# The similarity product merged into the second attention layer's linear passes, with a new order on all engines

### What is the reference?

```python
u = einsum('bnh,bmh->bnm', hidden, hidden) / sqrt(128)
delta = softmax(u) * adj
att = delta / (delta.sum(axis=2, keepdims=True) + 1e-10)
h_left, h_self, h_right = hidden @ Wl.T + bl, hidden @ Ws.T + bs, hidden @ Wr.T + br
ctx = upper(att) @ h_left + diag(att) @ h_self + lower(att) @ h_right
out = relu(ln_w * layernorm(ctx) + ln_b)
```

### Which lines change?

`H2T`, its copy and `sim` go. Two new tiles hold, for each pair of graphs, state | left, self and right weights | state, in 5 x 128 columns (`H2WH` high, `H2WL` low). GpSimd copies the weights in once. One product of 512 columns with the state as stationary operand then gives similarity and the three linear outputs, in one full bank for each graph. The exponential and the mask work on halves (`simA`, `simB`, `deA`, `deB`), in the banks of `hl`, and the bias passes come behind the exponential. The order of operations in a step changes on all engines; in the lists below, what stood in the step of `d` may now stand one step on as `e`. At the head, constants run ahead of the first group, the big row of biases is loaded last, and the splitting of the weights comes behind the first group's `u0e` (ScalarE) and `bn1` (VectorE).

```diff
-        H2T = sb("H2T", [G, N])
-        H2H = sb("H2H", [G, N], F32R)
-        H2L = sb("H2L", [G, N], F32R)
+        H2WH = sb("H2WH", [2, 5 * D], F32R)
+        H2WL = sb("H2WL", [2, 5 * D], F32R)
...
+        def h2_of(t):
+            return t[:].rearrange("p q (b n) -> p q b n", n=N)[:, :, 0:5:4]
+        def pair_banks(half):
+            b = BANKS["hlB" if half else "hlA"]
+            return PS[:, b:b + 2, :].rearrange("p b n -> p (b n)")
+        def pair_sim(half):
+            return pair_banks(half).rearrange("p (b n) -> p b n", n=N)[:, 0:8:7]
...
 # TensorE
-            def sim(g):
-                if g.has(2):
-                    pe.wait_ge(v_mix, g.n - 1)
-                pe.wait_ge(a_h2T, g.n + 1)
-                products("sim", lambda j: H2T[:, j], lambda j: H2T[:, j]).then_inc(pe_sim, 1)
             def hl(g, half):
-                wh, wl = w("wlsr", 0, 3)
-                for j in (2 * half, 2 * half + 1):
-                    o = PS[:, BANKS["hlB" if half else "hlA"] + j % 2, 0:3 * D]
-                    mm(o, H2H[:, j], wh, start=True, stop=False)
-                    mm(o, H2H[:, j], wl, start=False, stop=False)
-                    last = mm(o, H2L[:, j], wh, start=False, stop=True)
+                for e in range(2):
+                    o = PS[:, BANKS["hlB" if half else "hlA"] + e, :]
+                    own = slice(4 * D * e, 4 * D * e + D)
+                    both = slice(D * e, D * e + 4 * D)
+                    mm(o, H2WH[:, half, own], H2WH[:, half, both], start=True, stop=False)
+                    mm(o, H2WH[:, half, own], H2WL[:, half, both], start=False, stop=False)
+                    last = mm(o, H2WL[:, half, own], H2WH[:, half, both], start=False, stop=True)
                 return last
...
             def gruH(g):
-                if g.has(1):
-                    pe.wait_ge(v_de, g.n)
                 if g.has(1):
                     pe.wait_ge(v_hleA, g.n)
+                    pe.wait_ge(v_deA, g.n)
...
             def h1T(g):
                 if g.has(2):
                     pe.wait_ge(v_hleB, g.n - 1)
+                    pe.wait_ge(v_de, g.n - 1)
...
 # ScalarE
-            def h2Te(g):
-                act.wait_ge(pe_h2T, g.n + 1)
-                aa(H2T[:], bank("h2T"), ACT.Copy).then_inc(a_h2T, 1)
...
+            def simA(g):
+                act.wait_ge(pe_hlA, g.n + 1)
+                sim_exp(g, 0).then_inc(a_simA, 1)
...
             def u0e(g):
                 act.wait_ge(pe_u0, g.n + 1)
                 aa(UT[:], bank("u0"), ACT.Copy).then_inc(a_u0, 1)
+                if g.first:
+                    high_parts(0, STAGES)
...
 # VectorE
             def hleA(g):
-                dve.wait_ge(pe_hlA, g.n + 1)
+                dve.wait_ge(a_simA, g.n + 1)
                 add_bias(0).then_inc(v_hleA, 1)
-            def de(g):
-                dve.wait_ge(a_sim, g.n + 1)
-                vv.tensor_tensor(DE[:], bank("sim"), ADJT[:, g.slot], ALU.mult).then_inc(v_de, 1)
+            def deA(g):
+                dve.wait_ge(a_simA, g.n + 1)
+                masked(g, 0).then_inc(v_deA, 1)
...
 # GpSimd
-            pool.wait_ge(consts_in, 48)
...
+            constants()
...
             def rs1(g):
-                if g.first:
-                    constants()
                 rstd(1, g).then_inc(p_rs[1], 1)
             def rs2(g):
+                if g.first:
+                    pool.wait_ge(split_lo, stages_of("wlsr"))
+                    for half in (0, 1):
+                        for t, part in zip((H2WH, H2WL), w("wlsr", 0, 3)):
+                            last = pp.tensor_copy(t[:, half, D:4 * D], part)
+                    last.then_inc(lsr_copied, 1)
                 rstd(2, g).then_inc(p_rs[2], 1)
```

More of the change, by code:

```diff
@@ L212, in build @@
         out_stored = [sem(f"out_stored{s}") for s in range(4)]
-        consts_in = sem("consts_in")
+        cols_in = sem("cols_in")
+        eye_in = sem("eye_in")
+        bias0_in = sem("bias0_in")
+        rows_in = sem("rows_in")
         weights_in = sem("weights_in")
@@ L218, in build @@
         consts_pool = sem("consts_pool")
+        lsr_copied = sem("lsr_copied")
         consts_ready = sem("consts_ready")
         (pe_conv1, pe_msg, pe_gruH, pe_gruN, pe_gruX, pe_h3T, pe_g3, pe_sT, pe_u0, pe_hg, pe_fhom,
-         pe_dist, pe_y0, pe_gruT, pe_nmp, pe_h2T, pe_h1T, pe_sim, pe_hlA, pe_hlB, pe_conv2, pe_m, pe_ctx) = [
+         pe_dist, pe_y0, pe_gruT, pe_nmp, pe_h2T, pe_h1T, pe_hlA, pe_hlB, pe_conv2, pe_m, pe_ctx) = [
             sem("pe_" + s) for s in
-            "conv1 msg gruH gruN gruX h3T g3 sT u0 hg fhom dist y0 gruT nmp h2T h1T sim hlA hlB conv2 m ctx".split()]
+            "conv1 msg gruH gruN gruX h3T g3 sT u0 hg fhom dist y0 gruT nmp h2T h1T hlA hlB conv2 m ctx".split()]
         (a_hp, a_u0, a_xh1, a_h1T, a_h1H, a_c1, a_c1H, a_m, a_msg, a_sT, a_exp, a_nmH, a_xcH, a_r,
-         a_q2, a_z, a_nn, a_xh2, a_h2T, a_h2H, a_sim, a_ch, a_xh3, a_hn3, a_h3H, a_g3, a_fh, a_gate,
+         a_q2, a_z, a_nn, a_xh2, a_h2H, a_simA, a_simB, a_ch, a_xh3, a_hn3, a_h3H, a_g3, a_fh, a_gate,
          a_ex) = [sem("a_" + s) for s in
-                  ("hp u0 xh1 h1T h1H c1 c1H m msg sT exp nmH xcH r q2 z nn xh2 h2T h2H sim ch xh3 hn3 "
+                  ("hp u0 xh1 h1T h1H c1 c1H m msg sT exp nmH xcH r q2 z nn xh2 h2H simA simB ch xh3 hn3 "
                    "h3H g3 fh gate ex").split()]
         (v_sum, v_zd, v_deg, v_x1, v_c1L, v_msgp, v_s, v_slr, v_nmL, v_xm, v_xc, v_xcL, v_rq, v_ni,
-         v_dh01, v_dh, v_x2, v_hleA, v_hleB, v_de, v_diag, v_cc, v_den0, v_den, v_x3, v_h3L, v_mix01,
+         v_dh01, v_dh, v_x2, v_hleA, v_hleB, v_deA, v_de, v_diag, v_cc, v_den0, v_den, v_x3, v_h3L, v_mix01,
          v_mix, v_out0, v_out, v_h1L, v_at, v_h2L) = [sem("v_" + s) for s in
-                                  ("sum zd deg x1 c1L msgp s slr nmL xm xc xcL rq ni dh01 dh x2 hleA hleB de "
+                                  ("sum zd deg x1 c1L msgp s slr nmL xm xc xcL rq ni dh01 dh x2 hleA hleB deA de "
                                    "diag cc den0 den x3 h3L mix01 mix out0 out h1L at h2L").split()]
@@ L305, in _ @@
         def _(sp):
-            sp.dma_start(EYE[:], eye).then_inc(consts_in, 16)
-            sp.dma_start(COLV[:], cols).then_inc(consts_in, 16)
-            sp.dma_start(ROWV[:], rows.partition_broadcast(128)).then_inc(consts_in, 16)
+            sp.dma_start(COLV[:], cols).then_inc(cols_in, 16)
             def load(g):
@@ L326, in weights @@
             def weights():
+                sp.dma_start(EYE[:], eye).then_inc(eye_in, 16)
+                sp.dma_start(ROWV[:, 0:D], rows[0:D].partition_broadcast(128)).then_inc(bias0_in, 16)
                 sp.dma_start(W0[:], w0).then_inc(weights_in, 16)
@@ L329, in weights, with later_weights @@
                 sp.dma_start(THETA[:], theta).then_inc(weights_in, 16)
+            def later_weights():
+                sp.dma_start(ROWV[:, D:], rows[D:].partition_broadcast(128)).then_inc(rows_in, 16)
             def split_weights():
@@ L342, in one_step @@
                     load(group(0, 1, 0))
+                    later_weights()
                 elif g is not None and (not isinstance(turn, int) or turn * ROUND + step + 1 < GROUPS):
@@ L457, in adji @@
             def adji(g):
+                if g.first:
+                    pool.wait_ge(eye_in, 16)
                 pool.wait_ge(adjT_in[g.slot], (g.turn + 1) * 16)
@@ L470, in xb @@
             def xb(g):
+                if g.first:
+                    pool.wait_ge(bias0_in, 16)
                 pool.wait_ge(x_in[g.slot], (g.turn + 1) * 16)
@@ L492, in lnw @@
             def lnw(g):
+                if g.first:
+                    pool.wait_ge(rows_in, 16)
+                    small(pp.tensor_scalar(row_of("L2_gnn_ln_b"), row_of("L2_gnn_ln_b"), -1.0, None, ALU.add))
                 pool.wait_ge(a_ch, g.n + 1)
@@ L501, in one_step @@
                 a, b, c, d, e = (group(turn, step, lag) for lag in range(LAGS))
+                if b:
+                    xb(b)
+                if e:
+                    dl(e)
+                    di(e)
+                    hsd(e)
+                if c:
+                    cd(c)
+                if e:
+                    rs4(e)
+                if b:
+                    pw0(b)
+                if e:
+                    lnw(e)
+                if b:
+                    adji(b)
                 if d:
[L503 to L506, removed]
+                    rs2(d)
+                if e:
+                    lnb(e)
+                    rs3(e)
                 if b:
[L508 to L523, removed]
+                    rs1(b)
             schedule(one_step)
@@ L646, in xh2, with sim_exp, simB @@
                 affine(XH2, X2[:, p], RS[2][:, p], NR[2][:, p], ACT.Relu).then_inc(a_xh2, 1)
-            def h2Te(g):
-                act.wait_ge(pe_h2T, g.n + 1)
-                aa(H2T[:], bank("h2T"), ACT.Copy).then_inc(a_h2T, 1)
             def h2H(g):
```

(133 more changed lines are left out.)

22 lines of the change are left out of this document (5 added, 17 removed).

### What did one profiled run look like?

The page is one execution under the profiler, slowest core; times in us unless marked ns, Lnnn a source line. Parts: engine busy times, 40 slices in busy tenths (PEclk is TensorE's granted clock), DMA queues, the critical chain, the costliest instruction groups (busy, mean ns, idle before and its releaser), DMA issues.

```text
span 1138.2 us, 21726 instructions
## 1 busy us (share of the span) xinstructions
PE 1018.7 (90%) x7136; PEld 938.7 (82%) x7136; DVE 940.9 (83%) x3112; ACT 786.6 (69%) x1991; POOL 666.4 (59%) x1022
## 2 busy tenths in 40 slices
PE   1788999999999999999999999999999999999962
PEld 1677988889888888988888889888888988888852
DVE  4357988888898888888988888898888889888763
ACT  2455776877777777777777877777777777777653
POOL 6326656665666666666556665666666666656441
PEclk9988999999999999999999999999999999999986
DMA  6000110111111011111110111111011111100000
GB/s 189 29 20 1 29 34 6 39 37 39 38 38 38 7 32 38 39 38 38 39 32 8 37 39 39 38 38 38 5 34 38 38 39 38 38 19 11 10 10 18
DMA packets 69135, 37.97 MB, mean 33 GB/s; under 512 B 2336, under 2 KB 68384, under 8 KB 69024
## 3 DMA queue, kind: packets, MB, share of 16 engines
q1 hardware_dynamic: 69024, 36.59, 11.1%
HBM read 28.19 MB, written 8.39 MB: 32 GB/s over the span
## 4 chain that ended last, share of the span: by engine, by line
DVE 45%; PE 33%; POOL 12%; issue 4%; ACT 3%; DMA 1%; DVEq 0%; SPq 0%; POOLq 0%
PE banks L1075 8%; PE banks L1077 8%; PE banks L1076 8%; DVE ST L789 7%; POOL CH L498 3%; POOL CH L494 3%; POOL RS L421 3%; DVE X L826 3%; PE banks L1288 3%; PE banks L1289 2%; DVE HLR L935 2%; DVE MV L795 2%; DVE Q L909 2%; DVE banks L911 2%; ACT banks L633 2%
## 5 line engine op out<-in xcount | busy, mean ns | idle before, releaser
L1075 PE MATMUL banks<-SH,WHI 128*128 128x256 f32 x576 | 174.0, 302 | 17.4 <-DVE SL L839 17.4
L1077 PE MATMUL banks<-SH,WLO 128*128 128x256 f32 x576 | 166.4, 289 | 0.0
L1076 PE MATMUL banks<-SL,WHI 128*128 128x256 f32 x576 | 166.1, 288 | 0.0
L1075 PEld LDWEIGHTS banks<-SH,WHI 128*128 128x128 f32 x576 | 110.9, 193 | 24.4 <-issue 24.4
L419 POOL TENSOR_TENSOR VE<-MV,EPS 128x4 f32<-128x4 f32 x96 | 19.1, 199 | 174.4 <-DVE NM L797 174.4
L546 ACT ACTIVATE XH<-X,NR,RS 128x128 f32<-128x128 f32 x256 | 104.9, 482 | 14.8 <-POOL NR L423 14.7
L1076 PEld LDWEIGHTS banks<-SL,WHI 128*128 128x128 f32 x576 | 111.4, 193 | 0.0
L1077 PEld LDWEIGHTS banks<-SH,WLO 128*128 128x128 f32 x576 | 110.9, 193 | 0.0
L421 POOL TENSOR_TENSOR RS<-VE,MHALF 128x4 f32<-128x4 f32 x96 | 97.4, 1014 | 7.5
L1081 PE MATMUL banks<-EYE,XH 128*128 128x128 f32 x384 | 60.9, 282 | 44.7 <-ACT XH L546 25.5
L1081 PEld LDWEIGHTS banks<-EYE,XH 128*128 128x128 f32 x384 | 45.1, 142 | 59.8 <-DVE NML L884 28.1
(11 more groups left out here) (189 smaller groups left out, 3853.8 us busy)
## 6 DMA issues: line engine op xcount, KB each, us to landing
X<-in_x SPq DMA_DIRECT2D x32, 256.0 KB, 4.2
ADJ<-in_adj SPq DMA_DIRECT2D x32, 256.0 KB, 4.4
ADJT<-in_adjT SPq DMA_DIRECT2D x32, 256.0 KB, 3.1
out<-OUT SPq DMA_DIRECT2D x32, 256.0 KB, 3.4
ROWV<-in_rows SPq DMA_DIRECT2D x1, 513.5 KB, 5.7
X<-in_split_w SPq DMA_DIRECT2D x1, 512.0 KB, 6.2
WSTAGE<-in_split_w SPq DMA_DIRECT2D x1, 512.0 KB, 5.9
X3M<-in_split_w SPq DMA_DIRECT2D x1, 512.0 KB, 6.7
```

What stands on the lines that cost most here:

```text
L1075: mm(o, wh, hi, start=start, stop=False)
L1076: mm(o, wh, lo, start=False, stop=False)
L1077: return mm(o, wl, hi, start=False, stop=stop)
```

### What were the times without the change?

| what | before |
|---|---|
| median time, us | 1140.63 |
| time of the profiled execution, us | 1140.01 |
| its span, us | 1138.2 |
| busy, TensorE / VectorE / ScalarE / GpSimd, us | 1018.7 / 940.9 / 786.6 / 666.4 |
| busy from 400 to 700 us: TensorE / VectorE / ScalarE / GpSimd, us | 285.50 / 265.14 / 222.58 / 188.37 |
| first and last start of the copy to `H2T` (one for each group), us | 82.2 and 1095.0 |
| granted TensorE clock from 400 to 700 us | 1.00 |

### Faster or slower?

The kernel now needs 2.7% less time.

The changed kernel takes 1109.14 us (median of four runs, 1105.82 to 1111.21) against 1139.91 us for the kernel before in the same comparison: a ratio of 0.9725, with a 95% interval of 0.9713 to 0.9737. The profiled execution has a span of 1109.4 us, 28.8 us less than before.

A forecast was written before the change was run, and what follows sets the result against it. TensorE was taken to set the pace, busy 285.5 of 300 us, VectorE next. From 1140.6 us, 13 us of work, 32 us of waits and 3 us at the head came off: 1093 us, between 1074 and 1122.

The forecast's parts named there:

- 13 us of work: TensorE, each group: four similarity products out, twelve products widened to 512 columns; 0.41 us less, 13 us over 32 groups.
- 32 us of waits: TensorE's idle time, each group: about 1.0 of 1.66 us goes through earlier VectorE passes or reordered products; 32 us.
- 3 us at the head: Program start: GpSimd's constants run while input loads; the weights' splitting, moved behind the first group, fills part; 3 us gained.
- its prices: TensorE's second-layer products: 336 ns for 384 columns, 396 ns for 512; twelve widened products add 0.72 us a group.
- the three old waits: TensorE waits for low parts of aggregate and convolution input, and the bank-clearing bias pass: 6.1, 5.1, 3.7 us over nine groups.
- strongest way to the other side: ScalarE late with exponentials, gruH waiting about 1.4 us a group, old waits staying: 1170 us; chance of slower 0.08.

### Why was the prediction right, and which of its terms were off?

The direction was right and the time lay in the range: 1109.14 us, forecast 1093 us (1074 to 1122). The main cause of the outcome is that a step of the steady stretch fell from 32.88 to 31.61 us, 0.73 us of it idle time of TensorE and 0.52 us its work. The prediction had three terms, 13 us of work, 32 us of waits and 3 us at the head, 48 us together; the span fell by 28.8 us. The first two, 45 us together, came to 37.4 us; the head lost 4.0 us in place of gaining 3 us; and the end of the program, which the sum left out, lost 4.6 us.

**TensorE's work: forecast 0.41 us less for a group, measured 0.52 us.** The reason, four float32 similarity products against 128 more columns in twelve others, holds. But not all of the 0.52 us is the merge: with the new order alone, unmerged, TensorE's work fell from 31.29 to 31.14 us, and the merge then took 0.37 us more. The forecast took its prices from mean durations (336 and 396 ns), and the durations of neighbouring products overlap, so a price is better read from starts. In the merged kernel the twelve products of 512 columns run from 530.05 to 532.80 us, 229 ns each; unmerged, those of 384 columns run from 527.00 to 529.09 us, 174 ns each:

```profile
530.05 0.39 PE L1299 MATMUL banks<-H2WH 128*128 128x512 f32 x1
530.29 0.40 PE L1300 MATMUL banks<-H2WL,H2WH 128*128 128x512 f32 x1
...
532.80 0.60 PE L1129 MATMUL banks<-EYE,XH 128*128 128x128 f32 x4
```

```profile
524.05 1.13 PE L1119 MATMUL banks<-H2T 128*128 128x128 f32 x8
525.01 1.06 PE L1119 MATMUL banks<-AT,MSG 128*128 128x128 f32 x8
...
527.00 0.34 PE L1288 MATMUL banks<-WHI,H2H 128*128 128x384 f32 x1
...
529.09 0.60 PE L1113 MATMUL banks<-EYE,XH 128*128 128x128 f32 x4
```

The similarity took 525.01 - 524.05 = 0.96 us and the wider columns cost 12 x 55 ns = 0.66 us, so by starts the merge saves 0.30 us a group, where the busy times gave 0.37 us. The Trainium skill, "TensorE: Matmul & The Clock Gate", section "Back-to-back issue gap", gives for an isolated product at the full clock a gap that grows by 1/2.4 ns for each column, which makes an estimated 53 ns for 128 columns; the trace, with 55 ns at a granted clock of 1.00, agrees with that growth. For a stream of weight loads and products, as this one is, the same section states about 131 ns for each product of 512 columns; the trace has 229 ns, and the measurement decides.

**The waits: forecast 1.0 us less in a step, measured 0.73 us.** This is the term that was mis-sized among those in the step. That the new order removes the three old waits (for the low parts of the aggregate and of the convolution's input, and for the bias pass that clears a bank) was right: all 1.58 us went, and they went without the merge too. What would stay or come back was set too small: the forecast counted 1.66 us of old waits and left 0.66 us of idle time. It is 0.85 us, 0.45 us for the mask ahead of the product of the hidden state and 0.40 us ahead of the distance product. The second was not foreseen; it comes with the new order, as it is there without the merge too (10.6 us in 27 steps). The first of these was named, but its cause was not the late exponential. In one step of the kernel after, the first half's exponentials are done at 532.30 us, and VectorE comes to the bias pass at 533.08 us, behind its own output pass (ScalarE's line, then VectorE's):

```profile
532.12 0.18 ACT L691 ACTIVATION_READ_ACCUMULATOR banks<-banks 128x1 f32 x1
```

```profile
532.48 0.69 DVE L1054 SCALAR_TENSOR_TENSOR OUT<-FH,banks 128x512 f32<-128x512 f32 x1
533.08 0.95 DVE L974 TENSOR_TENSOR HLR<-banks,ROWV 128x768 f32<-128x768 f32 x1
533.95 0.74 DVE L979 TENSOR_TENSOR DE<-banks,ADJT 128x256 f32<-128x256 f32 x2
```

TensorE goes on at 534.62 us. Nor was this step an exception: from 120 to 1000 us VectorE waited for the exponentials once ahead of its 56 bias passes, for 0.5 us. With the part of the hidden product that writes these banks put last of its three, the wait was gone and the kernel took 1095.57 us.

**The head: forecast 3 us gained, measured 4.0 us lost up to the first copy of L2's state.** GpSimd's constants moved into the time in which the input loads, and the splitting of the weights moved behind the first group. The step that failed is that the splitting would only fill part of the gap that the constants left. It runs at just the time when GpSimd needs 0.2 us for the first group's variance, and that addition took 5.73 us; with the splitting held back until GpSimd was done, it took 0.20 us. The Trainium skill, "SBUF — State Buffer", section "Who interferes with whom", says that a VectorE instruction with two SBUF inputs contends with a GpSimd instruction that reads SBUF; both the 5.73 us and the 0.20 us agree. With the splitting held back the first copy of L2's state came at 81.3 us, against 86.2 us in the kernel after, 83.6 us with the old head put back and 82.2 us before the change. So in these traces the new head without the collision gains 2.3 us on the old one, near the 3 us of the forecast, and the collision costs 4.9 us. In the time none of this is clear of noise: 1106.55 us with the splitting held back and 1108.17 us with the whole old head put back, against 1109.14 us (1105.82 to 1111.21).

**The end: not in the sum, 4.6 us lost.** From the start of the last copy of the state to the start of the mask, 1099.03 - 1094.96 = 4.07 us passed before the change and 1068.50 - 1061.58 = 6.92 us after it. The chains of before and after (start us, us, what):

```profile
1094.96 0.61 ACT H2T L650
1095.70 2.06 PE banks L1087 x8
1097.79 1.22 ACT banks L661 x8
1099.03 0.70 DVE DE L949
```

```profile
1061.58 0.61 ACT H2WH L685
1062.20 0.70 DVE H2WL L887
1062.95 0.80 PE banks L1299
1063.75 0.43 PE banks L1300
...
1067.82 0.66 ACT banks L691 x4
1068.50 0.43 DVE DE L979
```

The last similarity now stands behind the low part and twelve wide products. TensorE had no product from 1055 to 1060 us, and from 1063.7 to 1066.7 us the granted clock is 0.50, the lower of its two levels (1.2 GHz): there the products take 0.43 us each, and the twelve take 4.87 us, against 2.75 us in the steady stretch at 1.00. Before the change the clock was 0.50 there as well (1096 to 1098 us), but only the four similarity products, 2.06 us, stood ahead of the exponential. The first 2.85 of the 4.6 us are lost up to the mask; the other 1.7 us were not taken apart.

**Merge and order do not add up.** The new order and head without the merge took 1130.53 us, 8.6 us less than before; the merge in the old order took 1222.57 us, 83.5 us more (both against 1139.08 us for the kernel before, run alongside); merge and order together took 1109.14 us. The merge moves the mask behind the wide products and into the next step, and in the old order VectorE then held the pass that clears TensorE's next bank behind a pass that waited for GpSimd: TensorE idled 3.62 us a step, 1.96 us of it for this pass. In the new order that clearing pass stands first. What the merge is worth in the new order hangs on the waits too. As the kernels stand it is 21.4 us, but the unmerged kernel, with its mask waited for only ahead of the part of the hidden product that writes that bank, took 1113.18 us, and so came within 4.0 us of the merged one. The merged kernel, given the matching edit, took 1095.57 us: 17.6 us less than that, with 0.38 us less work and 0.31 us less idle time in a step. The unmerged kernel still waited 0.33 us a step for the bias pass ahead of that product; no run took this out of it. The prediction's strongest way to the other side, ScalarE late with the exponentials, a wait of 1.4 us a group ahead of the hidden product and the old waits still there, did not happen: that wait is 0.45 us, VectorE waited for the exponentials once, and the old waits are gone.

### What carries over to other kernels?

Where products wait for banks to be cleared, give each part of a product its own wait and put the part that needs the late bank last: three calls exchanged were worth 13.6 us here (1109.14 to 1095.57 us), as much as the merge of a whole product promised. Before a change that moves a result later in a step, look at what stands behind its consumers in the other engines' fixed lists, since one waiting pass ahead of a clearing pass cost 1.96 us in each step of the merge in the old order, by an estimate over 31 steps 61 of its 83.5 us. Work moved off the chain at the head can still meet it through another engine, and the last group pays for every product put ahead of its result (here 2.85 us up to the mask).

### What did the runs show of the hardware that was not expected?

One GpSimd addition of 128x4 elements lasted 5.73 us, from 24.48 to 30.21 us, through six VectorE passes on two SBUF operands that ran back to back from 24.32 to 30.14 us: it did not get in between two of them. The other way about, when GpSimd's addition of two SBUF tiles began first (25.98 us, 1.26 us long), VectorE's first subtraction took 2.26 us, and the next one 1.21 us.
